# Expert blocks with a normalised output: one power for two blocks, normalisation and stores two blocks behind the statistics

## The edit

`raw`, `mv`, `ve` and `rs` get six places in place of two. The power is taken once for two blocks, on 128x4 elements, after the odd one's variance. Normalisation on VectorE and the stores on GpSimd run two blocks behind the statistics, where they ran one behind. The loads, TensorE and ScalarE programs are not touched.

```diff
-            raw = st.sb("raw", [P, 2, BT, P])
-            stats, mv = st.sb("stats", [P, 2, BT, 6]), st.sb("mv", [P, 2, BT, 2])
+            raw = st.sb("raw", [P, RING, BT, P])
+            stats, mv = st.sb("stats", [P, 2, BT, 6]), st.sb("mv", [P, RING, BT, 2])
...
-            ve, rs = st.sb("ve", [P, 2, BT]), st.sb("rs", [P, 2, BT])
+            ve, rs = st.sb("ve", [P, RING, BT]), st.sb("rs", [P, RING, BT])
...
                     j = k % 2
-                    if late(g, 2):
-                        dve.wait_ge(y_done, g - 1)
-                    nc.vector.tensor_tensor(raw[:, j, :, :], got, row(0), ALU.add).then_inc(raw_done, 1)
+                    if late(g, RING):
+                        dve.wait_ge(y_done, g - RING + 1)
+                    nc.vector.tensor_tensor(raw[:, k, :, :], got, row(0), ALU.add).then_inc(raw_done, 1)
...
                 def body(g, k):
                     output(g, k)
                     if norm:
-                        normalise(g - 1, (k - 1) % RING)
+                        normalise(g - 2, (k - 2) % RING)
 
                 output(0, 0)
-                for g in range(1, RING):
+                if norm:
+                    output(1, 1)
+                for g in range(2 if norm else 1, RING):
                     body(g, g)
                 ring(dve, RING, N, RING, body)
                 if norm:
+                    normalise(N - 2, (N - 2) % RING)
                     normalise(N - 1, (N - 1) % RING)
...
-                def rstd(g, k):
+                def rstd(g, k, count):
+
                     pool.wait_ge(var_done, g + 1)
-                    nc.gpsimd.tensor_tensor(rs[:, k % 2, :], ve[:, k % 2, :], core.neg_half[:, 0:BT],
-                                            ALU.pow).then_inc(rstd_done, 1)
+                    first = k - count + 1
+                    nc.gpsimd.tensor_tensor(flat(rs[:, first:k + 1, :]), flat(ve[:, first:k + 1, :]),
+                                            core.neg_half[:, 0:BT * count], ALU.pow).then_inc(rstd_done, count)
...
-                        rstd(g, k)
-                        store(g - 1, (k - 1) % RING)
+                        if k % 2:
+                            rstd(g, k, 2)
+                        store(g - 2, (k - 2) % RING)
...
-                    rstd(0, 0)
-                for g in range(1, RING):
+                    rstd(1, 1, 2)
+                for g in range(2 if norm else 1, RING):
                     body(g, g)
                 ring(pool, RING, N, RING, body)
                 if norm:
+                    if N % 2:
+                        rstd(N - 1, (N - 1) % RING, 1)
+                    store(N - 2, (N - 2) % RING)
                     store(N - 1, (N - 1) % RING)
```

More of the change, by code:

```diff
@@ L2764, in output @@
                     j = k % 2
-                    if late(g, 2):
-                        dve.wait_ge(y_done, g - 1)
-                    nc.vector.tensor_tensor(raw[:, j, :, :], got, row(0), ALU.add).then_inc(raw_done, 1)
+                    if late(g, RING):
+                        dve.wait_ge(y_done, g - RING + 1)
+                    nc.vector.tensor_tensor(raw[:, k, :, :], got, row(0), ALU.add).then_inc(raw_done, 1)
                     dve.wait_ge(raw_done, g + 1)
                     for t in range(BT):
-                        last = nc.vector.bn_stats(stats[:, j, t, :], raw[:, j, t, :])
+                        last = nc.vector.bn_stats(stats[:, j, t, :], raw[:, k, t, :])
                     last.then_inc(stats_done, 1)
@@ L2774, in output @@
                     for t in range(BT):
-                        last = nc.vector.bn_aggr(mv[:, j, t, :], stats[:, j, t, :])
+                        last = nc.vector.bn_aggr(mv[:, k, t, :], stats[:, j, t, :])
                     last.then_inc(aggr_done, 1)
                     dve.wait_ge(aggr_done, g + 1)
-                    nc.vector.tensor_scalar(ve[:, j, :], mv[:, j, :, 1], EPS, None, ALU.add).then_inc(var_done, 1)
+                    nc.vector.tensor_scalar(ve[:, k, :], mv[:, k, :, 1], EPS, None, ALU.add).then_inc(var_done, 1)
                 def normalise(g, k):
-                    j = k % 2
                     if late(g, RING):
@@ L2786, in normalise @@
                     for t in range(BT):
-                        last = nc.vector.scalar_tensor_tensor(out=raw[:, j, t, :], in0=raw[:, j, t, :],
-                                                              scalar=mv[:, j, t, 0:1], in1=rows[:, k, 1, :],
+                        last = nc.vector.scalar_tensor_tensor(out=raw[:, k, t, :], in0=raw[:, k, t, :],
+                                                              scalar=mv[:, k, t, 0:1], in1=rows[:, k, 1, :],
                                                               op0=ALU.subtract, op1=ALU.mult)
@@ L2792, in normalise @@
                     for t in range(BT):
-                        last = nc.vector.scalar_tensor_tensor(out=yout[:, k, t, :], in0=raw[:, j, t, :],
-                                                              scalar=rs[:, j, t:t + 1], in1=rows[:, k, 2, :],
+                        last = nc.vector.scalar_tensor_tensor(out=yout[:, k, t, :], in0=raw[:, k, t, :],
+                                                              scalar=rs[:, k, t:t + 1], in1=rows[:, k, 2, :],
                                                               op0=ALU.mult, op1=ALU.add)
```

## What the kernel has to compute

```python
def _moe_forward(x, Wg, W1, b1, W2, b2, gamma, beta):
    xf = x.reshape(-1, D)
    logits = xf @ Wg
    topv, topi = jax.lax.top_k(logits, TOP_K)                      # TOP_K = 2 of E = 8 experts
    gate_w = jax.nn.softmax(topv, axis=-1)
    h = jax.nn.relu(jnp.einsum('td,edh->teh', xf, W1) + b1[None])
    y = jnp.einsum('teh,ehd->ted', h, W2) + b2[None]
    mu = jnp.mean(y, axis=-1, keepdims=True)
    var = jnp.mean((y - mu) ** 2, axis=-1, keepdims=True)
    y = (y - mu) / jnp.sqrt(var + EPS) * gamma[None] + beta[None]
    y_sel = jnp.take_along_axis(y, topi[:, :, None], axis=1)
    out = jnp.sum(gate_w[:, :, None] * y_sel, axis=1)
```

## The kernel as it stood

| What | Value |
|---|---|
| Time, median of 3 runs | 3243.14 us (3241.85 to 3249.7) |
| The profiled execution's own time | 3244.2 us |
| Its span in the trace | 3242.4 us |
| First output of the stage on VectorE starts (L2767) | 2410.72 us |
| Last indirect store of the stage ends on GpSimd (L2820) | 2547.28 us |
| 2460 to 2500 us: busy DVE / POOL / PE, of 40.0 us | 31.64 / 34.15 / 24.09 us |
| 2460 to 2500 us: granted TensorE clock, DMA share | 0.59, 0.61 |
| GpSimd power (L2827), 39 in the stage | 750 ns each |
| GpSimd carrier (L2817), 39 in the stage | 201 ns each |
| GpSimd indirect store (L2820), two per block | 1004 ns each |

### Its profile

How to read it: one execution, slowest core, us unless ns; L and a number is a source line. 1 busy time by engine, 2 the same in 40 slices (tenths; PEclk the granted TensorE clock), 3 DMA queues, 4 the chain that set the end, 5 groups by cost and what they waited for, 6 DMA issues and landing times. The chain is left out here.

```text
span 3242.4 us, 48872 instructions
## 1 busy us (share of the span) xinstructions
PE 2473.1 (76%) x14085; PEld 1916.8 (59%) x14085; DVE 1815.2 (56%) x5383; ACT 1264.1 (39%) x2870; POOL 1490.5 (46%) x1421
## 2 busy tenths in 40 slices
PE   0079999998988977994469968498536499989993
PEld 0056666666655767993247758266434366779993
DVE  7978879788753670116764541677547566311114
ACT  1034334243365644552436634244112132435551
POOL 4156667566540244553120235344468437615552
PEclk9999999999999978997669979699556688999997
DMA  9799900000000016772000025100036321137776
GB/s 146 138 103 121 112 1 1 10 1 11 0 4 16 27 33 196 212 213 63 9 17 16 21 79 171 34 14 7 26 90 173 97 56 52 47 97 228 220 228 167
DMA packets 299805, 264.07 MB, mean 81 GB/s; under 512 B 49210, under 2 KB 262242, under 8 KB 299363
## 3 DMA queue, kind: packets, MB, share of 16 engines
q1 hardware_dynamic: 268034, 217.90, 31.7%
q0 software_dynamic: 23360, 39.95, 3.8%
q10 hardware_dynamic: 8224, 3.99, 0.5%
HBM read 170.04 MB, written 90.33 MB: 80 GB/s over the span
## 5 line engine op out<-in xcount | busy, mean ns | idle before, releaser
L1308 PE MATMUL l0a_ps_a<-s_zb,l0a_w 128*128 128x512 f32 x512 | 244.3, 604 | 12.5 <-DVE l0a_mid L1177 12.3
L1002 POOL TENSOR_TENSOR l0a_spec<-l0a_prods 128x1024 f32<-128x1024 f32 x64 | 166.6, 2603 | 149.2 <-DVE l0a_prods L926 149.1
L2820 POOL DMA_INDIRECT returned<-l3f_ex_yout,l3f_ex_back x158 | 155.2, 982 | 65.7 <-issue 65.2
L1320 PEld LDWEIGHTS l0a_ps_o<-l0a_w,l0a_mid 128*128 128x128 f32 x1024 | 132.1, 191 | 65.9 <-issue 49.5
L2733 ACT ACTIVATE l3f_ex_mid<-l3f_ex_ps_u,l3f_ex_weights 128x256 f32<-128x256 f32 x316 | 124.0, 475 | 107.8 <-PE l3f_ex_ps_u L2690 107.8
L2750 DVE TENSOR_SCALAR l3f_ex_back<-l3f_ex_xin 128x2 int32<-128x2 f32 x79 | 13.6, 172 | 267.3 <-PE l3f_ex_ps_o L2700 267.3
L926 DVE TENSOR_TENSOR l0a_prods<-l0a_ps_a,s_kf 128x1024 f32<-128x1024 f32 x128 | 150.6, 1219 | 20.1 <-PE l0a_ps_a L836 9.7
L2700 PEld LDWEIGHTS l3f_ex_ps_o<-l3f_ex_weights,l3f_ex_mid 128*128 128x128 f32 x1264 | 153.5, 192 | 4.1
L2700 PE MATMUL l3f_ex_ps_o<-l3f_ex_weights,l3f_ex_mid 128*128 128x128 f32 x1264 | 153.8, 275 | 0.0
L2690 PE MATMUL l3f_ex_ps_u<-l3f_ex_xt,l3f_ex_weights 128*128 128x256 f32 x632 | 151.9, 384 | 0.0
L2820 POOL DMA_INDIRECT returned<-l0f_ex_yout,l0f_ex_back x128 | 125.8, 983 | 53.4 <-issue 52.9
(11 more groups left out here) (704 smaller groups left out, 6882.9 us busy)
## 6 DMA issues: line engine op xcount, KB each, us to landing
l3f_ex_weights<-in_L_ffn_packed_dram SPq DMA_DIRECT2D x79, 514.0 KB
l0f_ex_weights<-in_L_ffn_packed_dram SPq DMA_DIRECT2D x64, 514.0 KB, 3.9
slots_in<-zero SPq DMA_DIRECT2D x1, 24897.0 KB, 216.9
l1f_ex_weights<-in_L_ffn_packed_dram SPq DMA_DIRECT2D x23, 514.0 KB, 4.4
l3f_ex_xin<-slots_in SPq DMA_DIRECT2D x79, 129.0 KB, 2.3
slots_in<-zero SPq DMA_DIRECT2D x1, 8256.0 KB, 84.7
l0f_ex_xin<-slots_in SPq DMA_DIRECT2D x64, 129.0 KB, 2.2
returned<-zero SPq DMA_DIRECT2D x1, 8192.0 KB, 108.0
```

The source lines that it names most:

```text
L1002: nc.gpsimd.tensor_tensor(self.spec[:, k, :, :, :].rearrange("p m g n -> p m (g n)"), pairs[:, :, 0, :], pairs[:, :, 1, :], ALU.add).then_ ...
L1308: last = nc.tensor.matmul(self.ps_u[:, t, part, :], self.w1[:, col:col + P], self.xt[:, i % 2, :], start=True, stop=True)
L1320: last = nc.tensor.matmul(self.ps_o[:, i % 2, P * g:P * g + P], self.mid[:, i % 2, m, P * g:P * g + P], self.w2[:, m, :], start=(m == 0), ...
L2820: nc.gpsimd.indirect_dma_start(core.returned[0:last_row + 1, :], bass.IndirectOffsetOnAxis(back[:, k, t:t + 1], 0), yout[:, k, t, :], None ...
```

## Forecast, written ahead of the run

The input ring's loop, an estimated 8.4 us over two bodies, was to bind the normed expert stage at 4.2 us each: 33 x 0.8 = 26 us more, less some 2 us, giving 3267 us, range 3251 to 3279.

## Measured

The kernel now needs 1.3% more time.

The changed kernel takes 3288.53 us (median of 3 runs, 3284.52 to 3289.66), against 3243.14 us before: a ratio of 1.0127, with a 95% interval of 1.0104 to 1.015. It is slower by about 45 us in the medians. The profiled execution took 3284.52 us with a span of 3282.7 us, 40.3 us more than the span before, and the 40 us can be placed.

A forecast was written before the change was run, and what follows sets the result against it.

The forecast's parts named there:

- The main cause: Normed expert stage: input-ring loads released one body later, so the loop spans two bodies, 4.2 us each; 26 us more.
- The saving on GpSimd: Normed expert stage: a power of 128x4 takes 1.05 us, 0.53 per block, leaving GpSimd at about 3.2 us.
- The term that was mis-sized: Ring loop: PE's transposes until the second product two blocks earlier is done, 1.32 us, about 1.9 at clock 0.6.
- The rest of the loop: Ring loop: 1.46 us to SyncE's issue, 2.34 until PE transposes, VectorE's body 3.29 less the 0.47 wait.
- The small terms: Normed expert stage, bodies outside the loop: some 2 us less.
- The way to the other side: Landing shortens, loop does not bind, GpSimd's 0.23 us for each of 36 blocks shows: 8 us, 3235 us; faster 0.06.

## Looking back

### Why it became slower, and why by more than predicted

**The main cause was predicted and is shown.** The loads of the input ring wait for normalised blocks, and normalising one block later lets each load go one body later. The ring's loop (SyncE's issue, the landing, TensorE's three products in order, VectorE's body) lasts about 9 us. It had three bodies to fit into and has two, so the period went from 3.36 to 4.50 us as a mean of 32 bodies. With that release alone put into the kernel before, it took 3287.01 us against 3247.82; with eight places in the input ring in place of six, the changed kernel took 3244.43 us. In that last run the power for two blocks and the stores two blocks behind are still there, so they cost nothing that the whole time shows; in its trace the block more that is left at the end takes 3.2 us.

**The saving on GpSimd was sized right and was hidden.** The prediction set about 3.2 us for GpSimd's work per block after the pairing. It showed as a period of 3.20 us as soon as the ring was long enough, and a power of 128x4 took 1.06 to 1.09 us against the 1.05 read from another stage. In the changed kernel itself GpSimd waits 35.9 us for VectorE, and nothing of the saving is left.

**The term that was mis-sized is TensorE's, and with it the period.** The prediction said 26 us more, from 33 bodies with 0.8 us each, and 3267 us in all, at most 3279; it measured 3288.53. TensorE's part of the loop runs from the transposes of one block to the end of the second product of the block two earlier. The prediction read it off one turn of the kernel before, at 1.32 us, and stretched that to 1.9 us by the stage's mean granted clock of about 0.6: a loop of 8.4 us (its own terms add up to 8.5) and a period of 4.2 us. In the changed kernel the granted clock is 0.50 over the whole middle of the stage, the lower of its two levels (1.2 GHz of 2.4). There the part takes 2.40 us, 2.52 until VectorE's output starts, and the loop came to 9.0 us. The rest of the loop held: issue 1.46, landing 2.37 against 2.34, VectorE's body 2.81 against 2.82 in one turn.

Some 0.6 us too little in a loop of two bodies is 0.3 us for each body, and so about 10 us of the 21.5 by which the forecast fell short. The ends of the stage (below) are another 6 us, and the rest lies outside the stage or between executions: the stage in the two traces grew by 40.8 us, the medians by 45.4.

The trace of the kernel before already had the right price. Of the 33 turns there that depend on a load that had to wait, 31 have complete records; 21 of these took 2.39 to 2.46 us for TensorE's part and only six the 1.31 to 1.32 us that were read. The mean clock of 0.6 mixes turns at either level, and the 1.9 us estimated from it lay below what most of them took. One slow turn of the kernel before, from 2479.54 to 2481.94 us, its first and last products:

```profile
2479.54 0.69 PE L2681 MATMUL l2f_ex_ps_t<-ident,l2f_ex_xin 128*128 128x128 f32 x2 [1.08 <-DMA l2f_ex_xin<-slots_in]
...
2480.88 1.06 PE L2700 MATMUL l2f_ex_ps_o<-l2f_ex_weights,l2f_ex_mid 128*128 128x128 f32 x4
```

In the changed kernel the clock depends on what TensorE does while it waits. With eight extra transposes for each body in these waits, whose results nothing reads, the granted clock was 0.91 from 2430 to 2470 us, where it was 0.50. TensorE's part up to the output fell from 2.52 to 1.44 us, the period from 4.50 to 4.07 us, and the kernel took 3275.07 us. The stage went from 177.4 to 161.1 us. These 16 us are what the way from 0.50 to 0.91 gives back in this loop; they are not the clock's share of the loss, because the stage had 0.62 before the change.

The Trainium skill says in "TensorE: Matmul & The Clock Gate", Part 1: The HAM clock gate, that the throttled state is the default and that activity releases the throttle. These two runs agree: 0.50 with the waits left empty, 0.91 with them filled.

**The small terms had the wrong sign.** The prediction took off some 2 us in bodies outside the loop. From the first to the fifth output it was 14.9 us against 11.5; 2.6 us of that stand before the fifth output, which is the first that depends on a load that had to wait (6.39 us after the fourth, against 3.78). From the 37th output to the last store it was 18.3 against 17.5. So 36.5 us come from the 32 bodies (32 x 1.14) and 4.3 from the ends: the 40.8 us of the stage.

**The way to the other side did not come.** It needed a shorter landing; the landing was 2.31 us in the median of the stage's turns, where it was 2.28 before, and the loop bound.

### What to carry to other kernels

Before a consumer is moved back by a stage, look for what its finish releases: a ring of n places with a lag of k gives a load only the bodies in between, and the loop of issue, landing and compute must fit into them, or the ring has to grow with the lag. When a new wait lands on TensorE, work the loop out at the lower clock level, and read the term off many turns of the trace before, not off one. A saving on the engine that sets the period is worth only as much as the next limit allows: nothing here, and with eight places in the input ring in place of six 0.16 us of period for each block, 5.3 us in all, of which a longer tail took 3.2.

### What the runs showed of the hardware that was not expected

Adding work to an engine that stood in the loop shortened the loop: eight extra transposes for each body took the granted TensorE clock from 0.50 to 0.91 and the stage from 177.4 to 161.1 us. More ring places did not keep the clock up. The kernel before with eight places for the input ring in place of six has, from 2480 to 2520 us (start:end, length, busy time and count of TensorE's matmuls and weight loads, VectorE, ScalarE and GpSimd, granted clock, DMA share, GB/s):

```profile
2480.00:2520.00 40.00, 30.23 (x95) 20.60 (x95) 31.48 (x140) 10.42 (x25) 34.21 (x48) 0.50 0.64 184
```

The granted clock is 0.50, and yet the period is 3.39 us as a mean of 32 bodies: in this stretch VectorE never waits for TensorE, so TensorE is not in the loop that binds. TensorE is busy there for 30.23 of 40 us, longer than the 25.02 us that went with 0.91 when the eight transposes were put into the changed kernel. So busy time alone does not tell the level, and why the clock stayed low in this run is not shown.
